# Feed-forward of a gated cross-attention block: VectorE's low halves of blocks 0 to 3 ahead of their sums, statistics and output scaling at later blocks

**Trace summary.** One profiled execution on the slowest core, in us unless ns is written; L12 is line 12 of the kernel. 1 busy time (PEld: TensorE's weight loads), 2 busy tenths in 40 slices (PEclk: granted clock), 3 DMA queues, 4 the chain that ended last, 5 costly groups with the idle time before them and its releaser, 6 DMA issues.

```text
span 888.1 us, 15767 instructions
## 1 busy us (share of the span) xinstructions
PE 822.6 (93%) x5854; PEld 501.0 (56%) x5854; DVE 734.0 (83%) x1051; ACT 412.8 (46%) x672; POOL 407.8 (46%) x308
## 2 busy tenths in 40 slices
PE   2639999999999999989999999999999999999996
PEld 2337888877777777754454444544544544445443
DVE  4468999999999998887859969879699598696895
ACT  1236665444433343345536545455365454453651
POOL 2122001988888820004616636447257265362471
PEclk9859999999999999999999999999999999999999
DMA  7007643111111000000000001001000000010001
GB/s 275 1 1 262 213 165 96 49 47 47 47 48 60 33 0 1 1 1 0 1 1 24 24 0 48 2 0 47 0 12 35 0 35 12 0 47 0 12 37 48
DMA packets 16545, 38.53 MB, mean 43 GB/s; under 512 B 1664, under 2 KB 2176, under 8 KB 16512
## 3 DMA queue, kind: packets, MB, share of 16 engines
q1 hardware_dynamic: 16512, 38.09, 12.2%
HBM read 29.69 MB, written 8.39 MB: 43 GB/s over the span
## 4 chain that ended last, share of the span: by engine, by line
PE 47%; ACT 3%; DVE 3%; issue 2%; DMA 0%; ACTq 0%; SPq 0%; DVEq 0%
PE R L1082 25%; PE Z L1071 18%; DVE gw L1186 2%; ACT gf L1149 2%; PE SB L1096 2%; ACT sq L1160 1%; PE XB L1063 1%; PE SB L1063 1%; ACT gw L1155 1%; DVE s L1191 1%; PE XB L1104 0%; DVE ob L1223 0%; DMA out<-ob 0%; DVE s L1194 0%; DVE g_st L136 0%
## 5 line engine op out<-in xcount | busy, mean ns | idle before, releaser
L1082 PE MATMUL R<-wt,gw 128*128 128x512 f16 x1024 | 236.6, 379 | 8.9 <-DVE gw L1186 8.9
L1037 POOL TENSOR_TENSOR s<-s,sq 128x512 f32<-128x512 f32 x112 | 160.3, 1431 | 132.4 <-ACT sq L1160 130.3
L1149 ACT ACTIVATE gf<-Z 128x512 f32<-128x512 f32 x128 | 75.8, 592 | 223.5 <-PE Z L1071 223.3
L1186 DVE SCALAR_TENSOR_TENSOR gw<-gf,wsc,gw 128x512 f16<-128x512 f32 x128 | 137.9, 1077 | 45.1 <-ACT gw L1155 44.5
L1082 PEld LDWEIGHTS R<-wt,gw 128*128 128x128 f16 x1024 | 99.7, 98 | 123.7 <-issue 12.9
L1194 DVE TENSOR_TENSOR s<-s,gf 128x512 f32<-128x512 f32 x112 | 149.2, 1333 | 0.0
L1071 PE MATMUL Z<-g_xt,wt 128*128 128x512 f16 x512 | 117.9, 379 | 1.1 <-PEq L549 1.1
L1071 PE MATMUL Z<-g_xt_odd,wt 128*128 128x512 f16 x512 | 117.7, 379 | 0.0
L1155 ACT ACTIVATE gw<-gf,wsc 128x512 f16<-128x512 f32 x128 | 92.4, 722 | 4.4
L668 PE MATMUL psum<-wo,ot 128*128 128x512 f16 x384 | 88.2, 379 | 6.5 <-DVE ot L839 6.5
L196 PE MATMUL psum<-xt,wq 128*128 128x256 f16 x768 | 91.4, 273 | 0.7 <-DVE pr L939 0.7
(11 more groups left out here) (144 smaller groups left out, 1109.3 us busy)
## 6 DMA issues: line engine op xcount, KB each, us to landing
xs<-x SPq DMA_DIRECT2D x16, 512.0 KB, 5.6
wt<-w_ffn SPq DMA_DIRECT2D x8, 1024.0 KB, 5.5
wc<-w_ffn SPq DMA_DIRECT2D x16, 512.0 KB, 3.3
out<-ob SPq DMA_DIRECT2D x32, 256.0 KB, 2.0
wt<-wk_t SPq DMA_DIRECT2D x1, 1024.0 KB, 6.5
wt<-wq_t SPq DMA_DIRECT2D x1, 1024.0 KB, 8.7
wt<-wv_t SPq DMA_DIRECT2D x1, 1024.0 KB, 11.7
wt<-wo_t SPq DMA_DIRECT2D x1, 1024.0 KB, 13.3
```

Source lines behind the costliest of these rows:

```text
L1037: g_.tensor_tensor(s12[:, 1], s12[:, 1], sq[:, h % 4], ALU.add).then_inc(s2_done, 1)
L1082: last = mm(R[tt][:, :], gw[:, a, h, tt * P:(tt + 1) * P], wpr[:, h, :], start=(h == 0 and a == 0), stop=(h == HB - 1 and a == 1))
L1149: a_.activation(gf[:, h % GR], Z[h % NZ][:, :], ACT.Gelu, scale=1.0 / X_SCALE).then_inc(gelu_done, 1)
L1186: v.scalar_tensor_tensor(gw[:, 1, h, :], gf[:, h % GR], wsc[:, h:h + 1], gw[:, 0, h, :], ALU.mult, ALU.subtract).then_inc(gw_ready, 1)
```

**Timings so far.**

| | before |
|---|---|
| median of 3 runs (lowest to highest), us | 890.75 (889.62 to 890.77) |
| the profiled execution's own time / its span, us | 889.9 / 888.1 |
| mean granted TensorE clock | 0.979 |
| busy: TensorE / VectorE / ScalarE / GpSimd, us | 822.6 / 734.0 / 412.8 / 407.8 |
| share of the chain that ended last: PE / ACT / DVE | 47% / 3% / 3% |

**Task.**

```python
def _L0_ffn_ref(x, W_fc, ln_w, ln_b, W_proj):
    h = jnp.einsum('btd,hd->bth', x, absmean(W_fc))      # ternary weights -1, 0, 1
    h = jax.nn.gelu(h, approximate=False)
    h = layernorm(h, ln_w, ln_b)
    return jnp.einsum('bth,dh->btd', h, absmean(W_proj))
x = x + jnp.tanh(g_xattn[0]) * _L0_xattn_ref(_layernorm(x, axis=-1), ctx_1024, ...)
x = x + jnp.tanh(g_ffn[0]) * _L0_ffn_ref(_layernorm(x, axis=-1), L0_ffn_W_fc, L0_ffn_ln_w, L0_ffn_ln_b, L0_ffn_W_proj)
```

**Change tried.** VectorE writes the low halves of blocks 0 to 3 without sums between them, and adds the sums of these four blocks after block 3's low half. The statistics of group g + 2 move from blocks 1 to 4 to blocks 4 to 7, and GpSimd's reciprocal root of them from its block 6 to its block 8. The output scaling of group g - 1 moves from blocks 6, 7, 8, 9 to blocks 8, 10, 12, 14.

```diff
+            NORM_AT = 4
@@ GpSimd
-                            if norm_ahead and h == 6:
+                            if norm_ahead and h == NORM_AT + GT:
                                 rstd(g + 2)
@@ VectorE
                     def group(g, par, first=False, second=False, final=False, norm_ahead=True):
                         for h in range(HB):
                             weigh_low(g, h)
-                            add_sum(g, h)
+                            if h == DQ - 1:
+                                for k in range(DQ):
+                                    add_sum(g, k)
+                            elif h >= DQ:
+                                add_sum(g, h)
...
-                            if norm_ahead and 1 <= h <= GT:
-                                norm_group(g + 2, (h - 1,), rest=(h == GT))
-                            if not first and 6 <= h < 6 + GT:
-                                finish(g - 1, h - 6, second)
+                            if norm_ahead and NORM_AT <= h < NORM_AT + GT:
+                                norm_group(g + 2, (h - NORM_AT,), rest=(h == NORM_AT + GT - 1))
+                            if not first and h in (8, 10, 12, 14):
+                                finish(g - 1, (h - 8) // 2, second)
```

**Predicted.** TensorE was taken to set the feed-forward's pace, with seven stops costing 8.9 us. Five groups gaining 0.4 us and two gaining 1.27 us sum to 4.5 us, taken as 4: 886.8 us, 8 in 10 between 882.0 and 891.5.

**Outcome.** New time over old: 0.9895, so faster.

| | before | after |
|---|---|---|
| median (lowest to highest) of 4 runs each, us | 890.76 (889.62 to 890.89) | 880.98 (880.39 to 882.06) |
| profiled execution's own time / its span, us | 889.9 / 888.1 | 881.2 / 879.5 |
| busy: TensorE / VectorE / ScalarE / GpSimd, us | 822.6 / 734.0 / 412.8 / 407.8 | 821.9 / 721.7 / 413.1 / 408.5 |

The ratio is 0.9895, 95% interval 0.988 to 0.9911: 9.8 us faster. The span fell by only 8.6 us because the profiled execution of after reached the feed-forward 1.41 us later (its first low half started at 401.03 instead of 399.62 us); from there the kernel gained 10.0 us.

The account below looks back on a forecast made before the run.

Parts of the forecast that it names:

- The stop is what bounds: First down-projection of a group: TensorE waits for VectorE's low half of block 3, 1.27 us seven times, 8.9 us.
- the low half of block 3 is ready before TensorE is free: Group start: VectorE can write block 3's low half until about 711.3; TensorE is free at 711.9, so the stop goes.
- VectorE's work stays the same in sum and only moves: VectorE over a group: no work disappears, it moves later, leaving a backlog to the end.
- 0.55 us of additional idle time: VectorE idles 3.0 us a group instead of 2.45, so the last input-transposition remainder ends about 0.55 us later.
- Some 0.8 us of wait comes back at the token sums: Group end: TensorE waits about 0.8 us for the last input remainder, leaving some 0.4 us gain in each of five groups.
- The backlog it was built on: VectorE after block 3: a backlog to the group's end, since output scaling also moves to blocks 8 to 14.
- Strongest way to the other side: Sums meeting more GpSimd operations: 1.5 us more VectorE time in five groups, 3 us lost, 893.8 us; slower overall 0.16.

**Why the prediction was wrong about the size.**

The main cause of the measured outcome: TensorE's seven stops at the first down-projection of groups 1 to 7 are gone. They cost 8.9 us of idle time, and 0.16 us more each: idle time is counted from the modelled end of the matmul ahead, while in an unbroken stream the next one starts 0.16 us before that end. So a group became 1.43 us shorter (60.13 us between first down-projections before, 58.70 after), 10.0 us in seven, against 9.8 measured. With the order of low halves and sums changed alone the kernel took 881.74 us; with the statistics and the output scaling moved alone, 890.41 us.

Step by step:

- *The stop is what bounds, and it is there seven times: 8.9 us.* Right, but the overlap of 0.16 us that each stop also loses was missing from it.
- *With the change the low half of block 3 is ready before TensorE is free.* Right: it ends 6.02 us after block 0's low half starts, and TensorE is free at 7.05. The prediction had 6.45.
- *VectorE's work stays the same in sum and only moves, so its 0.55 us of additional idle time comes out at the end of the group.* This is the step that failed, and by its first half. The idle time came out as forecast: 3.01 us in place of 2.45, all of it before blocks 1 to 3, and from there VectorE was busy to the end. But its work did not stay the same. From the first low half to the last input remainder group 5 took 48.78 us before, without its waits 46.33; after, 46.77 and 43.76, so 2.57 us less work. The size of the instructions was taken as fixed, while sums, low halves and output scalings take 0.7 us alone and up to 1.78 us when a GpSimd addition has begun just before. Of the low halves pulled ahead those of blocks 2 and 3 began 1.1 and 1.2 us after a GpSimd addition, when it was nearly over (each took 0.75 us, where they had taken 1.17 and 1.15). At the end of the group the sums of blocks 14 and 15 took 0.68 us where they had taken 1.75: before, VectorE waited there for ScalarE and each sum began 0.1 us behind GpSimd's addition; after, VectorE was late enough to begin block 14's when the addition was over, and block 15's low half 0.06 us ahead of it. Of low halves, sums and scalings over 1.4 us there were 14 in such a group before and 12 after.
- *Some 0.8 us of wait comes back at the token sums in each of five groups.* It did not: the remainder ended 1.6 us before them. That the dependence is real was shown by putting all output scalings into block 15: TensorE then waited 3.3 us there in six groups, and the kernel took 921.84 us. The term had the right mechanism and the wrong size, zero in place of 5 x 0.8 us. The backlog it was built on did arise, but 2.57 us of work were gone from it: put back, they would turn the 1.6 us of room into about 1.0 us of wait, an estimate close to the 0.8 forecast. Without this term the prediction's own sum is 8.9 us.
- *Strongest way to the other side: sums packed where GpSimd is dense cost VectorE 1.5 us more.* The sums of blocks 1 to 3 do take 1.7 to 1.8 us each after the change, but behind block 3's low half, where nothing waits; in all, VectorE's time fell.

What made block 3's low half late in the first place was not the amount of work between the low halves but GpSimd. With VectorE's order of before and GpSimd's additions of the first blocks cut to 4 of 512 columns, the first sum took 0.70 in place of 1.78 us, every stop went, and the kernel took 880.78 us. With only the statistics taken out from between, nothing was won: the waits for GpSimd grew by what was saved, the low half ended 8.18 us after block 0's start as before, and the kernel took 890.41 us. The Trainium skill, SBUF — State Buffer, section "SBUF: two separate sides", says that VectorE and GpSimd share a pair of ports as an exclusive lock, that a VectorE instruction with two inputs in SBUF needs it against a GpSimd one that reads there, and that whoever starts first keeps it. The traces agree: sums, low halves and output scalings, which have two such inputs, stretch by 1.0 to 1.1 us; the statistics (one input) and the input remainder (two, one of them in PSUM) stayed at 0.68 us wherever they stood; and GpSimd pays when it comes second, about 2.4 us in place of 1.3 for an addition that started 0.06 us behind a low half with a sum right after it (GpSimd's spans are rough in these profiles). One input alone is no safeguard: the scaling of the next input, also with one tensor input, took 0.53 to 1.12 us in the same group after the change; why was not tried.

What the two moves are worth by themselves is small and not settled by times: with the order changed alone a group lasts 0.14 us longer than with the whole change, and a weight load waits 0.20 us for block 11's low half.

**What to carry to other kernels.**

When a consumer waits for the last of several pieces, make the pieces first and put work that nobody waits for behind them; look at which intervening instructions are stretched by another engine, since removing an instruction that only fills such a wait wins nothing. Do not carry instruction times over to a new order as constants where two engines hold each other up: read the undisturbed and the disturbed duration and give both bounds. A new wait has to be derived from a deadline and a finishing time. Where the room is 1.0 us and a single instruction takes 0.7 or 1.75 us, the forecast of a wait is a range that includes none.

**What the runs showed of the hardware.**

A TensorE stop of 1.27 us in an otherwise busy stretch did not change the granted clock (1.00 before, in and behind it, 701 to 724 us of the kernel before), while one of 3.38 us was followed by about 6.7 us at 0.50, that is 1.2 GHz. Over six such stops, of 3.25 to 3.38 us, the halved clock cost 3.0 to 4.7 us each, as much again as the wait. What decides between the two was not tried.

Taking two statistics instructions of 0.68 us from between VectorE's low halves changed the end of the last one by 0.00 us (8.18 us after the start of the first both times): the next two-input instruction met GpSimd's addition earlier and took longer, 1.77 and 1.76 us in place of 1.17 and 1.15.
